# Gated linear attention and a mixture of experts: heads instead of row blocks as the outer loop

### What does this kernel compute?

```python
xn = layernorm(x)
q, f, v = silu(xn @ Wq.T), sigmoid(xn @ Wk.T), xn @ Wv.T
log_f = log_sigmoid(f); k = 1 - exp(log_f)          # per head, A = cumsum(log_f) in a chunk
scores = mask((q * exp(A)) @ (k * exp(-A)).T)
o = scores @ v + (q * exp(A)) @ S                   # S: state of the head, 128 x 128
S = exp(A_last) * S + (k * exp(A_last - A)).T @ v   # carried from chunk to chunk
x = x + rmsnorm(o) @ Wo.T                           # norm over all 16 heads of a row
xf = layernorm(x); top 2 of softmax(xf @ gate_w.T) are the weights comb
y = sum_e comb[e] * ((silu(xf @ w1[e].T) * (xf @ w3[e].T)) @ w2[e].T)
z = (silu(xf @ ws1.T) * (xf @ ws3.T)) @ ws2.T
out = x + y + z
```

### What does the change do?

The groups go head by head: after the first heads the order is (1, h), (2, h), (0, h + 1), (3, h), (4, h). All 19 tiles of 128 normalized rows are made in the first groups (two tiles per group in groups 0 to 5) and stay transposed in SBUF (`xT` has four blocks, `xpT` the 384 rows). The weights of k, q and v are read once (16 + 16 + 16 transfers), as float32 like the others. The state of the last tile of q = 4, which nobody reads, is left out. The head outputs of all 2048 rows are kept in `ob`; all 64 output products come behind the last group, with `wo` loaded over `xT`. The first eight tiles of the second norm are written straight to `s0x`, where they were stored and loaded again. The ring has 17 buffers, and its first loads wait for other things.

```diff
-QH = [(g % 2, g // 2) for g in range(32)] + [(g // 16, g % 16) for g in range(32, NG)]
+QH = [(0, 0), (1, 0), (0, 1), (1, 1), (2, 0), (2, 1), (3, 0), (3, 1), (4, 0), (4, 1), (0, 2)]
+for _h in range(2, H):
+    QH += [(1, _h), (2, _h)] + ([(0, _h + 1)] if _h + 1 < H else []) + [(3, _h), (4, _h)]
+NS = [4 if q in (1, 2, 3) else 3 for q, h in QH]
-NRING = 18
+NRING = 17
+LN_AT = {0: (7, 8), 1: (9, 10), 2: (11, 12), 3: (13, 14), 4: (15, 16), 5: (17, 18)}
...
-        self.xT = [at("xT%d" % i, [128, 16, 512], BF16, i * 16384) for i in range(2)]
-        self.wo = at("wo", [128, 16, D], BF16, 32768)
-        self.ob = at("ob", [128, 16, 512], BF16, 118784)
+        self.xT = [at("xT%d" % i, [128, 16, 512], BF16, i * 16384) for i in range(4)]
+        self.wo = [at("wo%d" % i, [128, 4, D], BF16, i * 16384) for i in range(4)]
+        self.ob = at("ob", [128, 16, TOK], BF16, 65536)
+        ring = [163840, 167936] + [65536 + 4096 * i for i in range(12)] + [135168, 139264, 159744]
...
     def pe_program(self, t):
...
+        for g in range(NG):
+            q = QH[g][0]
+            after = g + 1 < NG and QH[g + 1][0] > 0
+            before = g > 0 and QH[g - 1][0] > 0
+            units = VAT.get(g, ())
+            tiles = LN_AT.get(g - 1, ())
             if g + 1 < NG:
                 self.pe_k(t, g + 1)
             else:
-                self.pe_wo(t, 4, 0, 0, 0, 14)
+                self.pe_wo(t, 0, 0, 0, 12)
+            if before:
                 self.pe_o(t, g - 1)
+            for L in tiles[0:1]:
+                self.pe_ln(t, L)
+            for u in units[0:1]:
+                self.pe_v(t, u)
             self.pe_kt(t, g)
+            if after:
                 self.pe_q(t, g + 1, 0)
+            if q:
+                self.pe_sc(t, g)
             self.pe_u(t, g)
+            if after:
                 self.pe_q(t, g + 1, 1)
+            if before:
                 self.pe_ss(t, g - 1)
+            for L in tiles[1:2]:
+                self.pe_ln(t, L)
+            for u in units[1:2]:
+                self.pe_v(t, u)
+        self.pe_wo(t, 0, 2, 0, 12)
+        for n in range(16):
+            for dg in range(4):
+                self.pe_wo(t, n, dg, 12 if n == 0 and dg < 3 else 0)
...
     def dve_program(self, v):
...
+        for g in range(NG):
+            for L in LN_AT.get(g - 1, ()):
+                self.dve_norm(v, L)
...
+            for L in LN_AT.get(g, ()):
+                self.dve_stats(v, L)
...
+    def pool_wo(self, p, i):
+        p.wait_ge(self.t_k, SLOT[i + 1, 15] + 1)
+        p.wait_ge(self.t_q, own(SLOT[i + 1, 15]))
+        p.wait_ge(self.t_v, VN[7, i + 1, 1] + 1)
+        for f in range(4):
+            p.dma_start(self.wo[i][:, f, :], self.wo_t[4 * i + f, :, :]).then_inc(self.d_wo[i], 16)
...
     def pool_chunk(self, p, c):
-            if c == 0:
-                p.wait_ge(self.t_k, NG - 1)
-            elif c == 2:
-                p.wait_ge(self.t_v, 80)
-            elif c == 6:
-                p.wait_ge(self.t_ss, 64)
-                p.wait_ge(self.v_T, t_count(NG - 1, 3))
-            elif c == 14:
-                p.wait_ge(self.t_wo, 64)
+        if c == 0:
+            p.wait_ge(self.t_o, 64)
+        elif c == 2:
+            p.wait_ge(self.t_wo, 64)
...
     def sp_acc(self, s, a):
-        elif b == 2:
-            for i in range(3):
-                s.wait_ge(self.d_sc[i], 32 * len(range(i, 16, 3)))
-        elif b < 5:
-            s.wait_ge(self.t_wo, 64)
+        elif b < 6:
+            s.wait_ge(self.t_u3, HN[0, 7, 1])
+            s.wait_ge(self.d_x2, 16 * 16)
```

More of the change, by code:

```diff
@@ L18 @@
 PRE = 384
-NG = 80
 CAP = 640
@@ L66 @@
 for _g, (_q, _h) in enumerate(QH):
-    PO.append(_at.get("own"))
     PH.append(_at.get(_h))
     TC.append(_tc)
[L70 to L73, removed]
+    _tc += NS[_g]
+    _on += 1 if _q else 0
     ON.append(_on)
     _at[_h] = _g
[L77 to L89, removed]
-VN = {u: i for i, u in enumerate(VU)}
-LEFT = (1, 2, 3, 4, 6)
+VAT = {3: [(0, 2, 0), (0, 2, 1)], 4: [(1, 0, 0), (1, 0, 1)], 5: [(0, 3, 0), (0, 3, 1)],
+       6: [(1, 1, 0), (1, 1, 1)], 7: [(0, 4, 0), (0, 4, 1)], 8: [(1, 2, 0)], 9: [(1, 2, 1)],
+       10: [(1, 3, 0)], 11: [(1, 3, 1)], 12: [(1, 4, 0), (1, 4, 1)]}
+_rest = [(j, b, a) for j in range(2, 8) for b in range(5) for a in range(2)]
+for _g in range(14, NG):
+    if QH[_g][0] and _g != SLOT[3, 12]:
+        _n = 2 if _g + 1 < NG and QH[_g + 1][0] == 0 else 1
+        VAT[_g], _rest = _rest[:_n], _rest[_n:]
+VU = [(0, 0, 0), (0, 0, 1), (0, 1, 0), (0, 1, 1)] + [u for g in sorted(VAT) for u in VAT[g]]
+VN = {u: i for i, u in enumerate(VU)}
+VSLOT = {u: g for g in VAT for u in VAT[g]}
+NV = len(VU)
+WVUSE = ((0, 2, 4, 6, 7), (1, 3, 5))
+WVBUF = {j: b for b in range(2) for j in WVUSE[b]}
+NX1 = 19
+NSTG = 9
+LN_AT = {0: (7, 8), 1: (9, 10), 2: (11, 12), 3: (13, 14), 4: (15, 16), 5: (17, 18)}
 LATE = ((1, 2), (3, 4), (6,))
@@ L163, in __init__ @@
[L163 to L171, removed]
@@ new lines, in __init__ @@
+        self.xp = [at("xp%d" % i, [128, D], BF16, 65536 + 4096 * (4 + i)) for i in range(NSTG)]
+        self.zt = at("zt", [128, D], BF16, 65536 + 4096 * 13)
+        self.xpT = at("xpT", [128, 16, PRE], BF16, 131072)
+        self.v = [at("v%d" % i, [128, 19, 256], BF16, p) for i, p in enumerate((143360, 161280))]
+        self.wv = [at("wv%d" % i, [128, 4096], BF16, p) for i, p in enumerate((153088, 122880))]
+        self.wk = [at("wk%d" % i, [128, D], BF16, 171008 + 4096 * i) for i in range(2)]
@@ new lines, in __init__ @@
+        self.wq = [at("wq%d" % i, [128, D], BF16, 179200 + 4096 * i) for i in range(2)]
+        self.xn2 = [at("xn2_%d" % i, [128, D], BF16, 131072 + 4096 * i) for i in range(3)]
+        self.y1 = [at("y1_%d" % i, [128, D], F32, 143360 + 8192 * i) for i in range(2)]
+        self.x2T = at("x2T", [128, D], BF16, 159744)
+        self.s0x = [at("s0x%d" % i, [128, 4, D], BF16, 172032 + 16384 * i) for i in range(2)]
+        o = 187392
+        self.th = at("th", [128, 512], BF16, o)
+        self.ramp = at("ramp", [128, 128], F32, o)
@@ new lines, in __init__ @@
+        self.AB = at("AB", [128, 1040], F32, o + 1024)
+        self.FW = at("FW", [128, 1040], F32, o + 5184)
+        self.kd = at("kd", [128, 512], BF16, o + 9344)
+        self.kT = at("kT", [128, 512], BF16, o + 10368)
+        self.qt = [at("qt%d" % i, [128, 512], BF16, o + 11392 + 1024 * i) for i in range(2)]
+        self.scb = at("scb", [128, 512], BF16, o + 13440)
+        self.sq = at("sq", [128, 512], BF16, o + 14464)
+        self.Sp = at("Sp", [128, 512], BF16, o + 15488)
+        self.Tt = at("Tt", [128, 3, 128], F32, o + 16512)
@@ L454, in pe_wo, with pe_v @@
-    def pe_wo(self, t, q, tt, dg, f0=0, f1=16):
+    def pe_v(self, t, u):
+        j, q, a = u
+        n = VN[u]
+        m = 1 if (q, a) == (0, 1) else 2
+        w, c = WVBUF[j], WVUSE[WVBUF[j]].index(j)
+        t.wait_ge(self.a_ln, 2 * (ln_index(q, 2 * a + m - 1) + 1))
+        b = self.take(t, ("v", n), (self.a_v, n + 1))
+        for i in range(m):
+            r = (2 * a + i) * 128
+            for k in range(16):
+                if i == 0 and k % 8 == 0:
+                    t.wait_ge(self.d_wv[w][k // 8], 16 * (c + 1))
+                ins = t.matmul(self.ps[:, b, i * 256:(i + 1) * 256], self.x_of(q)[:, k, r:r + 128],
+                               self.wv[w][:, k * 256:(k + 1) * 256], start=(k == 0), stop=(k == 15))
+        ins.then_inc(self.t_v, 1)
@@ L456, in pe_wo, with v_tile @@
+    def v_tile(self, g, i):
+        q, h = QH[g]
+        r = 4 * q - 1 + i if q else i
+        return self.v[h // 2 % 2][:, r, (h % 2) * 128:(h % 2 + 1) * 128]
+    def pe_wo(self, t, n, dg, f0=0, f1=16):
         if f0 == 0:
[L457 to L460, removed]
+            t.wait_ge(self.a_sq, own(SLOT[n // 4 + 1, 15]))
+            self.take(t, ("wo", n, dg), (self.v_y1, 4 * n + dg + 1))
+        b = self.bank["wo", n, dg]
@@ L534, in pe_kt @@
             t.wait_ge(self.a_kT, g)
-        for i in range(4 if QH[g][0] else 3):
+        for i in range(NS[g]):
             ins = t.transpose(self.pbf(4)[:, i * 128:(i + 1) * 128],
@@ new lines, in pe_program @@
+            for u in units[1:2]:
[4 more added lines that the diff above has]
+                self.pe_wo(t, n, dg, 12 if n == 0 and dg < 3 else 0)
+                if (n, dg) == (0, 3):
+                    self.pe_o(t, NG - 1)
+                if (n, dg) == (1, 0):
+                    self.pe_ss(t, NG - 1)
+                if n == 0 and dg == 0:
+                    t.wait_ge(self.d_cst, 32)
+                if dg == 0 and n >= 2:
+                    self.pe_gate(t, n - 2, self.take)
+                if dg == 2 and n >= 2:
+                    self.pe_rank(t, n - 2, self.take)
+                if dg == 3 and n >= 1:
+                    self.pe_x2(t, n - 1, self.take)
@@ L842, in act_ln, with act_rs @@
                    self.pbf(b).rearrange("p (k t) -> p k t", t=128)).then_inc(self.a_ln, 1)
```

(216 more changed lines are left out.)

635 lines of the change are left out of this document (208 added, 427 removed).

### What did one profiled run look like?

The page is one execution under the profiler, slowest core; times in us unless marked ns, Lnnn a source line. Parts: engine busy times, 40 slices in busy tenths (PEclk is TensorE's granted clock), DMA queues, the critical chain, the costliest instruction groups (busy, mean ns, idle before and its releaser), DMA issues.

```text
span 2391.8 us, 44119 instructions; the slowest of 8 cores (2353.3 to 2391.8 us)
## 1 busy us (share of the span) xinstructions
PE 2222.3 (93%) x15680; PEld 1398.4 (58%) x15688; DVE 1066.3 (45%) x2176; ACT 699.7 (29%) x1346; POOL 334.5 (14%) x539
## 2 busy tenths in 40 slices
PE   5999998989998999999999899989989999988986
PEld 4666554555645665556444467857656697683432
DVE  5676665666656765666542221121111211211366
ACT  3444542355515552344321102121111211111000
POOL 1110110111101110111111010111101021021230
PEclk9999999999999999999999999999989999998998
DMA  7999986779839885799799589899999999999998
GB/s 121 193 196 211 204 158 150 193 139 163 146 139 185 162 143 131 185 184 163 135 251 230 123 231 172 167 188 186 231 193 185 168 183 211 189 204 190 245 305 288
DMA packets 110701, 444.99 MB, mean 186 GB/s; under 512 B 12416, under 2 KB 12432, under 8 KB 100368
## 3 DMA queue, kind: packets, MB, share of 16 engines
q0 software_dynamic: 76640, 278.47, 68.8%
q1 hardware_dynamic: 33840, 163.59, 19.7%
HBM read 577.84 MB, written 109.05 MB: 287 GB/s over the span
## 4 chain that ended last, share of the span: by engine, by line
PE 64%; DMA 20%; DVE 8%; issue 4%; ACT 1%; DVEq 0%; POOL 0%; SPq 0%; ACTq 0%; POOLq 0%
PE ps L773 13%; PE ps L449 10%; PE ps L729 10%; DMA wr<-w_t 9%; PE ps L462 8%; PE ps L423 6%; PE ps L434 6%; PE ps L740 6%; DVE FW L1120 3%; DMA eo<-eos 2%; DMA out<-acc 2%; DMA acc<-y1d 1%; DMA xp<-x_own 1%; DVE Tt L1173 1%; DMA out<-y 1%
## 5 line engine op out<-in xcount | busy, mean ns | idle before, releaser
L773 PE MATMUL ps<-wr,gb 128*128 128x512 bf16 x1152 | 261.9, 391 | 34.7 <-DMA wr<-w_t 34.7
L434 PE MATMUL ps<-xT,wq 128*128 128x512 bf16 x1024 | 247.6, 385 | 11.0 <-ACT th L876 5.1
L1608 POOL DMA_DIRECT2D wr<-w_t x240 | 128.5, 548 | 879.9 <-PE ps L740 354.6
L729 PE MATMUL ps<-xg,wr 128*128 128x256 bf16 x2048 | 244.5, 273 | 4.4 <-ACT eos L1080 4.4
L740 PE MATMUL ps<-xg,wr 128*128 128x0 bf16 x2048 | 244.9, 273 | 0.0
L462 PE MATMUL ps<-wo,ob 128*128 128x512 bf16 x1024 | 231.4, 385 | 10.8 <-DVE y L1300 4.9
L449 PE MATMUL ps<-wv,xT 128*128 128x256 bf16 x2048 | 234.3, 273 | 4.7 <-ACT xT L841 1.9
L1060 ACT ACTIVATE sil<-ps 128x256 bf16<-128x256 f32 (+2 forms) x160 | 74.7, 470 | 560.0 <-PE ps L729 427.3
L423 PE MATMUL ps<-xT,wk 128*128 128x512 bf16 x1024 | 231.4, 379 | 3.1 <-DMA wk<-wk_t 2.7
L1450 DVE TENSOR_TENSOR gb<-sil,ps 128x256 bf16<-128x256 bf16 (+1 forms) x128 | 62.3, 488 | 362.7 <-PE ps L729 280.6
L773 PEld LDWEIGHTS ps<-wr,gb 128*128 128x128 bf16 x1152 | 114.9, 100 | 179.0 <-issue 51.6
(11 more groups left out here) (162 smaller groups left out, 2565.0 us busy)
## 6 DMA issues: line engine op xcount, KB each, us to landing
wr<-w_t POOLq DMA_DIRECT2D x240, 512.0 KB, 32.8
wv<-wv_t POOLq DMA_DIRECT2D x64, 512.0 KB, 6.7
wk<-wk_t POOLq DMA_DIRECT2D x64, 512.0 KB, 11.8
wq<-wq_t POOLq DMA_DIRECT2D x64, 512.0 KB, 11.1
xs<-x2T SPq DMA_DIRECT2D x40, 512.0 KB, 19.1
y1d<-y SPq DMA_DIRECT2D x20, 1024.0 KB, 5.4
xst<-xs SPq DMA_DIRECT2D x40, 512.0 KB, 20.6
eo<-eos SPq DMA_DIRECT2D x40, 512.0 KB, 9.5
```

The costliest lines, as they stand in the source:

```text
L434: ins = t.matmul(self.ps[:, b, :], self.wq[i % 2][:, k * 128:(k + 1) * 128], self.xT[q % 2][:, k, :], start=(k == 0), stop=(k == 15))
L729: ins = t.matmul(self.ps[:, bk, 0:w], self.wr[c % NRING][:, k * 128:(k + 1) * 128], rhs, start=(k == 0), stop=(k == 15))
L773: ins = t.matmul(self.ps[:, bk, :], lhs, self.wr[c % NRING][:, dg * 512:(dg + 1) * 512], start=(ic == 0), stop=(ic == 7))
L1608: p.dma_start(self.wr[c % NRING][:, :], src).then_inc(self.d_wr[c % NRING], 16)
```

### How fast was the old version?

| | us |
|---|---|
| time, median of 3 (2375.62 to 2623.88) | 2375.75 |
| span of the profiled execution, slowest core (core 4; the others from 2353.3) | 2391.8 |
| TensorE matmuls busy | 2222.3 (93%) |
| VectorE busy | 1066.3 (45%) |
| ScalarE busy | 699.7 (29%) |
| first expert product (the chain of waits) | at 1229.93 |
| granted TensorE clock, core 4 | 0.976 |

### What was expected?

TensorE was taken to bound attention, with idle time around block changes and weight loads removable: 2376 - 46 (idle time and states) + 12 (early norms) + 5 (output weights) + 11 (ring) = 2358 us, 8 in 10 between 2315 and 2395.

### Faster or slower?

Slower: a run takes 1.4% more time than it did.

The kernel after takes 2408.64 us (median of 4, 2406.76 to 2410.52), the kernel before 2376.85 us (median of 4; 2375.62 to 2377.95 but for one at 2623.88): a ratio of 1.0135, 95% interval 1.0109 to 1.0162, so about 32 us slower.

The account below looks back on a forecast made before the run.

Parts of the forecast that it names:

- The gain around the blocks of rows: Attention, block changes and weight loads: about 35 of 41 us TensorE idle time goes from 240 to 840 us, perhaps 8 more behind.
- the 17.29 us called the largest piece of idle time: Attention, 240 to 840 us: a load of the output weights, taken as the largest piece of removable TensorE idle time.
- the first groups, charged with 12 us: Groups 0 to 5: normalizing twelve more row tiles there, beside VectorE's scan chain, adds 12 us of new TensorE idle time.
- The step that failed: Groups 0 to 5: from 29.7 us of VectorE time for 48 statistics to 12 us of new TensorE idle time.
- The transition, charged with 5 us: End of attention: the last quarter of the output weights loads only after the last q product, mostly covered, costing 5 us.
- The ring, charged with 11 us: Start of experts: twelve ring buffers load only after the last output product; the first block has slack, so 11 us.
- its 3 us for the states: Attention: dropping sixteen last states, saving TensorE some 3 us of work.
- The slower side: Late ring loads not absorbed, 40 us, and crowded norms in early groups, 55 us: 2425 us; slower by over 2%: 0.07.
- The range: Whole kernel: time between 2315 and 2395 us, held at 8 in 10.

### Why was the prediction wrong?

The prediction was 2358 us, a little faster; the kernel takes 2408.6 us, 1.35% more. Point by point:

**The gain around the blocks of rows came, nearly as said.** The prediction had 35 of 41 us of idle time going between 240 and 840 us, and 8 us more behind. On the profiled cores the idle time fell from 41.3 to 21.1 us there, 20 us, and by 7 us more in the rest of the groups (840 to 1150 us before, 840 to 940 us after). The clock gave more: the time lost to idling and low clock together (the span less busy time times granted clock, mean of the cores) fell from about 51 to 22 us and from 13 to 3 us, some 39 us of the 43. With the order by heads TensorE is busy for 96 to 97% of the stretch from 240 to 840 us, at full clock. One reading behind the gain was wrong, without harm to it: the 17.29 us called the largest piece of idle time are the length of a load in the chain of waits, and TensorE waited 3.6 us for it. The largest wait of the kernel before, between 240 and 1230 us, was 14.0 us for VectorE to normalize tiles, and that is work which the change moved into the first groups.

**The main cause: the first groups, charged with 12 us, cost about 54.** All twelve late tiles are normalized in the first seven groups, and only from there do the products of blocks 2 to 4 have rows to work on. In the 180 us from 60 to 240 us, TensorE does 112.6 us of work at full clock (busy time times granted clock, mean of the cores) where the kernel before does 167.0. The idle time explains 38 us of it (50.3 against 11.9), the clock, which falls after the longer gaps, the other 16. With the norms of those tiles left out, and the v products and transposes so placed that none takes the bank of a q product too early, this work is 166.5 us, the expert stage starts 54.8 us earlier (1197.8 instead of 1252.6) and the kernel takes 2361.4 us: faster than before, by some 15 us. So the early stretch alone turns the gain into a loss. A caution: that kernel leaves work out which the kernel before also does, so it measures what the early groups cost, not what a repaired kernel would reach.

**The step that failed** is the one that put 12 us of new idle time on the crowded norms. It went from the 29.7 us that VectorE spends on 48 statistics to 12 us without a step between, and VectorE's busy time is not what TensorE waits for. A pair of tiles is a chain: statistics of 2.47 us for one tile and for the other, the roots, two norms, then the transposes, with TensorE's stream in order behind them. From 60 to 240 us TensorE waits 19.3 us for normalized tiles on the profiled core, 10.4 us at the longest. ScalarE loads a table for the roots and another to come back, 1.28 us each; the first runs while the second tile's statistics are taken, the second stands ahead of the gates of the next group. The Trainium skill, "ScalarE: Activation LUTs", section "What ACT_TABLE_LOAD costs", gives the same 1283 ns for one load.

Two things were not looked for at all: the three PSUM banks, in which a second v product in a group waits some 4.6 us for the q factors (18.7 us in four waits), and the clock. The parts do not add. Taking out the norms alone starts the experts 24 us earlier; the wait for the bank stays at 18.4 us, and the clock, 0.79 from 60 to 140 us and 0.90 from 140 to 240 us on the profiled core, rises only to 0.83 and 0.95. New places for the v products and transposes with the norms kept give 3 us: the wait for the bank is gone, but that for the norms grows to 28.9 us and the clock falls to 0.76 and 0.78. Both together give 54.8 us, with the clock at 1.00 and 0.98. How the 54 us divide between norms, bank and clock is therefore not shown.

**The transition, charged with 5 us, costs about 12.** The mechanism was named, a late load of output weights, and mis-sized. Sixteen loads of 512 KB crowd behind the last k, q and v products; TensorE idles 15.8 us for them. With three quarters of them not loaded the experts start 11.8 us earlier in the mean of the cores, but the kernel took 2410 to 2413 us all the same; in each of the three runs behind these times two neighbouring cores ran at a lower clock and one of them set the time, and in the profiled execution they started the experts at 1253 and 1255 us, as late as ever.

**The ring, charged with 11 us, costs nothing that the two traces show.** The expert stage takes 1146.1 us after and 1145.8 before. The first block has slack, as the prediction said: DMA goes from a share of 0.68 to 0.95 between 1320 and 1440 us and TensorE's busy time stays at 113.4 us. With the sizes measured here, and its 3 us for the states left as they are, the prediction's sum would be 2376 - 42 + 54 + 12 = 2400 us, 9 us under the measured time. This rest stays open. A similar rest is seen with the norms alone left out: the experts start 2 us earlier than in the profiled execution of before (1228.5 against 1230.8), and yet the kernel takes 2391 to 2397 us, 14 to 20 more than the median of before. That profiled execution was some 15 us over the median; if it lost them in its expert stage, the late ring loads cost about what was charged, and no trace decides it.

**The slower side** was named with the right mechanism, crowded norms, and with 2425 us; its 55 us for them is close to the 54 measured. Its other half, 40 us for ring loads that are not absorbed, is not seen in the trace, and the 40.16 us behind it are again the length of a load in the chain: TensorE waited 6.3 us for it in the kernel before. The range ended 14 us below the measured time.

### What carries over to other kernels?

A loop order that reuses weights needs all its rows at the start, and this kernel paid for them there, where little else is ready; look at that first stretch as a chain of one tile through all engines and not as busy time. Count the takes of each PSUM bank between a product and the next that reuses the bank, whenever a group gets one product more. Read idle time from the list of waits, not from the length of a load in the chain. And compare stretches by busy time times granted clock: with the v products and transposes moved and the norms kept, the idle time fell from 50.3 to 32.6 us and the work rose only from 112.6 to 114.8 us.

### What did the runs show of the hardware?

The clock did not only move between its two levels. It stood at 0.81 for stretches in which TensorE was hardly idle, and went to 1.00 while the work was the same: on all cores with the v products and transposes moved and the norms kept, on cores 0 and 1 with three quarters of the output weights left out, and on cores 2 and 3 with the tiles normalized behind the scan. The first of these kernels, core 2:

```profile
180.00:200.00 20.00, 20.00 (x121) 11.19 (x120) 10.74 (x21) 9.48 (x19) 2.12 (x4) 0.80 0.18 27
...
220.00:240.00 20.00, 19.97 (x124) 12.40 (x124) 7.82 (x13) 6.16 (x12) 0.00 (x0) 0.81 0.01 1
240.00:260.00 20.00, 19.81 (x133) 13.08 (x131) 11.96 (x26) 8.01 (x17) 0.00 (x0) 0.81 0.01 1
...
280.00:300.00 20.00, 20.00 (x150) 13.55 (x149) 8.35 (x19) 7.42 (x15) 2.12 (x4) 1.00 0.60 102
```

The 32 matmuls of a v product take 4.37 us in this state, 3.66 us at full clock. The Trainium skill, "TensorE: Matmul & The Clock Gate", section "Seeing it yourself", knows a third state of 13/16 of the clock, 0.8125, and ties it to a whole die with three or more cores in dense work. The ratio agrees; that it holds while the load lasts does not, since here it ends under unbroken work, and with the output weights left out cores 0 and 1 had it while core 2, on the same die, did not. What starts and ends it stays open.
